# The last image's second LayerNorm and gate logits leave the mixer and run beside the experts' first tile

## What was changed

The first two tiles' rows (images 0 and 1) are loaded at the end of the mixer, into the memory of the input image. The memory that both blocks need is taken from the area that both keep. The pieces `ln2`, `n2`, `t3` and `lg` of the last image are skipped in the mixer, and the experts' block does the same work: moments ahead of `x_lo(0)`, the normed rows after it, the transposes in the middle of the first matmuls of tile 0, the logits after the transposes of tile 1. `route_first` now comes after the VectorE work of tile 0 and after the copy of the logits.

```diff
@@ mixer: program, SyncE
+                    if STAGE.get(name) == "D" and isinstance(s, int) and s == NIMG:
+                        continue
...
                 if not (isinstance(b, int) and b + 1 >= NIMG):
                     load_image(sp, m, x, b + 1)
+                else:
+                    sp.wait_ge(s_xnout, 16 * 2)
+                    for r in range(2):
+                        sp.dma_start(m["xt"][r], m["xd"][r * T:(r + 1) * T, :].rearrange("(m p) w -> p m w", p=P)).then_inc(
+                            m["s_xtile"][r], 16)
@@ experts: SyncE
-            load(0, 0, 0)
             h_tile(0)
-            load(1, 1, T)
             slice_(0)
             h_tile(1)
+            sp.wait_ge(s_nxn, 2)
+            sp.dma_start(rows(m["h_dram"], NTOK - T), m["hout"]).then_inc(s_nout, 16)
+            sp.dma_start(rows(m["xd"], NTOK - T), m["xn"]).then_inc(s_nout, 16)
+            load(2, 0, 2 * T)
             slice_(1)
             sp.dma_start(rt["tile_no"], consts[:, K_TI:K_TI + NX]).then_inc(s_ti, 16)
-            load(2, 0, 2 * T)
+            sp.wait_ge(s_nout, 32)
@@ experts: GpSimd
+            pool.wait_ge(s_nmv, 1)
+            nc.gpsimd.tensor_scalar(m["rs2"], m["mv2"][:, :, 1:2], EPS, None, ALU.add).then_inc(s_neps, 1)
+            pool.wait_ge(s_neps, 1)
+            nc.gpsimd.tensor_tensor(m["rs2"], m["rs2"], m["halfs"].rearrange("p (m o) -> p m o", m=2),
+                                    ALU.pow).then_inc(s_nrs, 1)
+            pool.wait_ge(s_nout, 32)
@@ experts: ScalarE
             x_hi(0, 0)
-            step(0, 0)
+            for n in range(4):
+                silu(0, n)
+                h_hi(0, 0, n)
+                if n == 1:
+                    act.wait_ge(s_nt, 1)
+                    A(m["xnT"], PRE[:, :].rearrange("p (k t) -> p k t", k=KC), ACT.Copy).then_inc(s_ntc, 1)
+            x_hi(1, 1)
@@ experts: VectorE
+            for mt in range(2):
+                v_.bn_stats(m["stat2"][:, mt, :], m["hout"][:, mt, :]).then_inc(s_nst, 1)
+            for mt in range(2):
+                dve.wait_ge(s_nst, mt + 1)
+                last = v_.bn_aggr(m["mv2"][:, mt, :], m["stat2"][:, mt, :])
+            last.then_inc(s_nmv, 1)
             x_lo(0, 0)
+            dve.wait_ge(s_nrs, 1)
+            for mt in range(2):
+                v_.tensor_scalar(m["xn"][:, mt, :], m["hout"][:, mt, :], m["mv2"][:, mt, 0:1], m["rs2"][:, mt, :], ALU.subtract,
+                                 ALU.mult).then_inc(s_nxn, 1)
+            front(0, 0)
+            dve.wait_ge(s_nlg, 1)
+            v_.tensor_copy(m["logits"][:, (NT - 2) * NE:NT * NE], TOT[:, 0:2 * NE]).then_inc(s_nlgc, 1)
+            dve.wait_ge(s_nlgc, 1)
             route_first(nc, dve, rt, m, s_step)
-            front(0, 0)
             route_second(nc, dve, rt, m, s_step, s_diff, s_chosen)
             front(1, 1)
@@ experts: TensorE
             tx(0, 0)
-            l1(0, 0, 0)
+            l1(0, 0, 0, range(0, 2))
+            pe.wait_ge(s_nxn, 2)
+            for k in range(KC):
+                for mt in range(2):
+                    last = nc.tensor.transpose(PRE[:, k * W + mt * P:k * W + (mt + 1) * P], m["xn"][:, mt, k * P:(k + 1) * P],
+                                               m["ident"])
+            last.then_inc(s_nt, 1)
+            l1(0, 0, 0, range(2, 4))
             tx(1, 1)
+            pe.wait_ge(s_ntc, 1)
+            for mt in range(2):
+                for k in range(KC):
+                    last = nc.tensor.matmul(TOT[:, mt * NE:(mt + 1) * NE], m["xnT"][:, k, mt * P:(mt + 1) * P], m["wg"][:, k, :],
+                                            start=k == 0, stop=k == KC - 1, skip_group_check=True)
+            last.then_inc(s_nlg, 1)
             l1(1, 1, 0)
             tx(2, 0)
             pe.wait_ge(s_chosen, 1)
```

More of the change, by code:

```diff
@@ L93, in build @@
         sd = nc.dram_tensor("slot_table", (P * NHALF, 2), F32).ap()
-        keep = Arena([scratch[:, 0:2600]])
+        keep = Arena([scratch[:, 0:8960]])
         ident = keep.take(P, F32)
@@ L104, in build @@
         ones = keep.take(P, F16)
-        rest = scratch[:, 2600:32000]
+        rest = scratch[:, 8960:32000]
         mix = Arena([rest] + [f[:, NEARLY * UNIT:(NE + 1) * UNIT] for f in ff])
@@ L110, in build @@
             pairs=pairs, tile_expert=tile_expert, iota_e=iota_e, tri=tri, ones=ones, ff=ff, psum=psum, rest=rest)
+        kept_memory(keep, m)
         mixer_memory(mix, m)
@@ L115, in build @@
         m["s_lo"] = root.enter_context(nc.semaphore("mixer_weights_lo"))
+        m["s_xtile"] = [root.enter_context(nc.semaphore(f"x_tile_in{r}")) for r in range(2)]
         setup_block(nc, m, x, consts, taps, edge_taps, w_in, w_out, bias_row, d_row, w_gate)
@@ L118, in build, with kept_memory @@
         expert_block(nc, m, consts, w_ffn, out)
+def kept_memory(a, m):
+    small = lambda n: a.take(2 * n, F32).rearrange("p (m n) -> p m n", m=2)
+    m["wg"] = a.take(KC * NE, F32).rearrange("p (k e) -> p k e", k=KC)
+    m["halfs"] = a.take(2, F32)
+    m["ximg"] = a.take(6 * W, F32).rearrange("p (c m w) -> p c m w", c=3, m=2)
+    m["xt"] = [m["ximg"][:, r] for r in range(2)]
+    m["hout"] = a.take(2 * W, F32).rearrange("p (m w) -> p m w", m=2)
+    m["xn"] = a.take(2 * W, F32).rearrange("p (m w) -> p m w", m=2)
+    m["xnT"] = a.take(2 * W, F32).rearrange("p (k t) -> p k t", k=KC)
+    m["stat2"], m["mv2"], m["rs2"] = small(6), small(2), small(1)
 def mixer_memory(a, m):
@@ L130, in mixer_memory @@
     m["d_row"] = a.take(NH, F32)
-    m["wg"] = a.take(KC * NE, F32).rearrange("p (k e) -> p k e", k=KC)
-    m["halfs"] = a.take(2, F32)
     m["edge_taps_hi"] = a.take(4, F16)
     m["zero"] = a.take(W, F32)
-    m["ximg"] = a.take(6 * W, F32).rearrange("p (c m w) -> p c m w", c=3, m=2)
     m["greyf"] = a.take(2 * W, F32).rearrange("p (m w) -> p m w", m=2)
@@ L158, in mixer_memory @@
     m["ogT"] = [a.take(2 * DI, F16).rearrange("p (m c t) -> p m c t", m=2, c=4) for _ in range(2)]
-    m["hout"] = a.take(2 * W, F32).rearrange("p (m w) -> p m w", m=2)
-    m["xn"] = a.take(2 * W, F32).rearrange("p (m w) -> p m w", m=2)
-    m["xnT"] = a.take(2 * W, F32).rearrange("p (k t) -> p k t", k=KC)
     m["stage"] = a.take(NEARLY * UNIT // NIMG, F32)
@@ L164, in mixer_memory @@
     m["stat"], m["mv"], m["rs"] = small(6), small(2), small(1)
-    m["stat2"], m["mv2"], m["rs2"] = small(6), small(2), small(1)
     m["mi"], m["ab"], m["ex"], m["ln"], m["sp"] = small(NM), small(16), small(16), small(16), small(16)
@@ L461, in _ @@
             program(sp, dict(split=grey, w=w, px=px, t3=t3))
-            sp.wait_ge(s_hout, 16 * NIMG)
-            sp.wait_ge(s_xnout, 16 * NIMG)
+            sp.wait_ge(s_hout, 16 * (NIMG - 1))
+            sp.wait_ge(s_xnout, 16 * (NIMG - 1))
             sp.wait_ge(s_xfill, 16 * 5)
@@ L1194, in expert_block @@
         n_splitting = NSPLIT // 2 + 1
-        s_x = [sem(f"x_tile_in{r}") for r in range(2)]
+        s_x = m["s_xtile"]
         s_xg = [sem(f"x_rows_gathered{r}") for r in range(2)]
@@ L1208, in expert_block @@
         s_on = sem("ffn_waits_parted")
+        s_nst, s_nmv, s_neps, s_nrs, s_nxn, s_nt, s_ntc, s_nlg, s_nlgc, s_nout = (sem(n) for n in (
+            "last_stats", "last_mean_var", "last_eps", "last_rstd", "last_xn", "last_xnT_psum", "last_xnT_sbuf",
+            "last_logits_psum", "last_logits_sbuf", "last_rows_stored"))
         a = Arena([m["rest"]])
         pair = lambda ap: ap.rearrange("p (m w) -> p m w", m=2)
-        xt = [pair(a.take(2 * W, F32)) for _ in range(2)]
+        xt = m["xt"]
         xT = [[a.take(KC * T, F16).rearrange("p (k t) -> p k t", k=KC) for _ in range(2)] for _ in range(2)]
@@ L1514, in tx_gathered, with l1 @@
                 transposed(i, r)
-            def l1(i, r, u):
+            def l1(i, r, u, ns=range(4)):
                 wait(pe, s_xl, i + 1)
-                for n in range(4):
+                for n in ns:
                     wait(pe, s_silu, 4 * i + (n - 3))
```

## What the kernel has to compute

```python
h = edge(x)                                             # 16 x 256 x 256
h = h + mixer(layernorm(h), w_in, w_out, dt_bias, D)
u = layernorm(h)                                        # the second LayerNorm
gate_logits = u @ gate_w.T                              # 4096 x 8
gates, idx = top_k(gate_logits, 2); gates = softmax(gates)
out = h + shared_w2(silu(shared_w1(u))) + sum_k gates[k] * w2[idx_k](silu(w1[idx_k](u)))
```

## Where the time went without the edit

| what | us |
| --- | --- |
| median of 3 runs (lowest, highest) | 1299.04 (1298.2, 1299.7) |
| the profiled execution, its own time | 1298.11 |
| span of the profiled execution | 1296.1 |
| PE / VectorE / ScalarE / GpSimd busy | 1170.7 / 797.0 / 697.0 / 492.2 |
| mean granted TensorE clock (1 is full) | 0.935 |
| ScalarE copy of the last image's transposed rows, 128x512 float32 (L581) | 0.60 |
| TensorE, the last image's transposes (L1044) and logits (L1052), granted clock 0.50 | 1.11 and 1.87 |
| VectorE copy of 128x16 logits (L842) | 0.17 |
| VectorE, moments of the last image (L659, L663) | 0.75 and 0.42 |

### One profiled run, no edit

One profiled execution on the slowest core, in us unless ns is written; L12 is line 12 of the kernel. 1 busy time (PEld: TensorE's weight loads), 2 busy tenths in 40 slices (PEclk: granted clock), 3 DMA queues, 4 the chain that ended last, 5 costly groups with the idle time before them and its releaser, 6 DMA issues. The chain is left out here.

```text
span 1296.1 us, 29057 instructions
## 1 busy us (share of the span) xinstructions
PE 1170.7 (90%) x9822; PEld 1005.7 (78%) x9823; DVE 797.0 (61%) x1515; ACT 697.0 (54%) x1288; POOL 492.2 (38%) x531
## 2 busy tenths in 40 slices
PE   2698888898888899888768999999999999999998
PEld 1477777787777777777657899899999999999997
DVE  6578888887888888877837764333333333333332
ACT  2566655666655666655515775444444444444443
POOL 0323434323433333333300775144444444444421
PEclk9888888998888998888958999999999999999999
DMA  5111122221022222011212653123333333332325
GB/s 169 41 58 40 36 74 74 75 73 53 23 70 73 73 73 73 14 60 50 65 45 71 211 190 122 50 41 49 49 49 49 49 49 49 49 49 49 57 42 163
DMA packets 61987, 88.97 MB, mean 69 GB/s; under 512 B 8882, under 2 KB 52578, under 8 KB 61874
## 3 DMA queue, kind: packets, MB, share of 16 engines
q1 hardware_dynamic: 44290, 65.64, 15.8%
q0 software_dynamic: 17072, 20.61, 10.0%
q10 hardware_dynamic: 576, 2.09, 0.5%
HBM read 56.41 MB, written 26.88 MB: 64 GB/s over the span
## 5 line engine op out<-in xcount | busy, mean ns | idle before, releaser
L323 PE MATMUL bank<-scratch,ffn_lo 128*128 128x256 f16 x1008 | 277.6, 275 | 0.0
L1370 ACT ACTIVATE scratch<-bank 128x512 f32<-128x512 f32 x220 | 130.8, 595 | 260.2 <-PE bank L323 245.4
L1416 DVE SCALAR_TENSOR_TENSOR scratch<-scratch 128x512 f16<-128x512 f32 x220 | 152.4, 696 | 171.0 <-ACT scratch L1375 171.0
L321 PE MATMUL bank<-scratch,ffn_hi 128*128 128x256 f16 x880 | 241.3, 274 | 7.0 <-DVE scratch L1409 7.0
L321 PE MATMUL bank<-ffn_hi,scratch 128*128 (+1 forms) x880 | 239.9, 273 | 1.8 <-DVE scratch L1424 1.8
L322 PE MATMUL bank<-scratch,ffn_hi 128*128 128x256 f16 x880 | 241.3, 274 | 0.0
L323 PE MATMUL bank<-ffn_hi,scratch 128*128 (+1 forms) x880 | 239.9, 273 | 0.0
L322 PE MATMUL bank<-ffn_lo,scratch 128*128 (+1 forms) x880 | 239.9, 273 | 0.0
L1337 POOL DMA_INDIRECT h_sum<-scratch x78 | 125.7, 1611 | 206.8 <-DVE scratch L1431 194.9
L321 PE MATMUL bank<-scratch 128*128 128x256 f16 (+3 forms) x512 | 153.6, 311 | 27.1 <-PEq L178 24.1
L322 PE MATMUL bank<-scratch 128*128 128x256 f16 (+3 forms) x512 | 154.1, 309 | 0.0
(11 more groups left out here) (216 smaller groups left out, 2575.3 us busy)
## 6 DMA issues: line engine op xcount, KB each, us to landing
scratch<-in_x SPq DMA_DIRECT2D x16, 768.0 KB, 5.9
scratch<-in_w_ffn SPq DMA_DIRECT2D x16, 640.0 KB
ffn_lo<-in_w_ffn SPq DMA_DIRECT2D x16, 512.0 KB, 5.0
h_sum<-ffn_lo SPq DMA_DIRECT2D x16, 256.0 KB, 4.2
x_rows<-ffn_lo SPq DMA_DIRECT2D x16, 256.0 KB, 4.4
scratch<-x_rows SPq DMA_DIRECT2D x16, 256.0 KB
scratch<-h_sum SPq DMA_DIRECT2D x16, 256.0 KB, 2.9
ffn_hi<-scratch SPq DMA_DIRECT2D x8, 448.0 KB, 6.3
```

Of the source, the lines that this page charges most:

```text
L321: pe.matmul(out, a[0], b[0], start=start, stop=False, skip_group_check=True)
L323: return pe.matmul(out, a[1], b[0], start=False, stop=stop, skip_group_check=True)
L1370: A(hs[n % 2], H[n][:, :], ACT.Silu, scale=inv1).then_inc(s_silu, 1)
L1416: STT(hT[r][1][:, c, :], hs[n % 2].rearrange("p (c t) -> p c t", c=2), S_FH, hT[r][0][:, c, :], ALU.mult, ALU.subtract).then_inc(s_hl, 1)
```

## Measured

The edit saved 0.52% of the run time.

The changed kernel takes 1292.55 us (median of 6 runs, 1290.08 to 1294.69) against 1299.37 us (median of 6, 1296.71 to 1300.87) for the kernel before: a ratio of 0.9948 with a 95% interval of 0.9935 to 0.9961, that is 5.1 to 8.4 us less. The profiled execution took 1292.86 us.

A forecast was written before the change was run, and what follows sets the result against it. A chain of short pieces on all engines was taken to set the time around the border: 9.6 us earlier, less 0.6 and 2.8, leaves 6.2, so 1299.0 - 6.2 = 1292.8 us, range 1290.3 to 1295.6.

The forecast's parts named there:

- The start of the first expert matmul: At the block border: expected near 671.5 us in place of 681.06, 9.6 us earlier.
- the entry to the experts' block with its transposes: After the last residual sum: transposes of tile 0 start about 0.6 us later, the first expert matmul 2.5 us after that.
- The copy of the transposed rows: In ScalarE's chain of tile 0: the added copy costs 0.6 us.
- The added transposes and logits on TensorE: On TensorE around tile 0: they fall mostly into its wait before tile 1.
- The first part of the choice of experts: In VectorE's line after tile 0: no longer hidden, it costs 2.8 us together with the copy of the logits.
- TensorE's lead: At TensorE's second matmul of tile 1: larger lead lost waiting some 4 us instead of 0.89; 6.2 us remain.
- VectorE's line is dense from the choice to the first output: On VectorE from the chosen experts to the first output: unchanged and dense, up to 709.86 us before the change.
- The clock: Over the shortened gap at the border: a clock staying at its full level would give another 1.3 us.
- The way to end slower: Tile 1's wait and split tile 0 keep the clock lower some 15 us, late stores delay loads: 1301 us, slower 0.02.

The follow-up runs named there:

- early load alone: The changed kernel with the last image's LayerNorm, transposes and logits back at the mixer's end, only the two early loads kept: 1296.27 us.
- move alone: The changed kernel without the early loads, the first two tiles loaded at the start of the experts' block: 1295.05 us.
- two other kernels: The changed kernel with the exp of the logit gap behind tile 1 (1287.03 us), or the choice's first part ahead of tile 0's VectorE work (1287.00 us).

## Review

### Why the prediction was right, and where its terms were off

The main cause of the gain: at the end of the mixer the last image's LayerNorm, stores, transposes and logits, the block border and the load of the first tile stood one after the other, 12.67 us from the last residual sum to the first expert matmul, with TensorE busy for only 4.1 of them. The change leaves 2.37 us. 10.30 us go, 3.35 us come back in tile 0 and in the choice of experts, and 7.0 us reach the end. With the early load alone the kernel took 1296.27 us, with the move alone 1295.05, with both 1292.55, against 1299.0 to 1299.4 before: both parts are needed. At the border the move is the larger one (7.49 us by itself, the load 3.14); at the end of the program the runs don't separate them.

- The start of the first expert matmul was forecast 9.6 us sooner and came 10.30 us sooner. The mis-sized term is the entry to the experts' block with its transposes: taken as 3.1 us from the residual sum to the matmul, measured 2.37. The border cost 0.33 us instead of 0.6, and the transposes ran at the full clock, 0.63 us in place of 1.11.
- The copy of the transposed rows in ScalarE's chain of tile 0 was forecast to cost 0.6 us; tile 0 took 0.47 us longer. The size was about right, but in part by luck, because the term left out a second piece. The chain that ended last runs through TensorE, where the last image's transposes stand between the matmuls of tile 0 for 0.44 us. The copy ends at 678.58 us, and the matmuls that the next silu needs as well end at 678.54: the two delays ran side by side, and no run separates them.
- The added transposes and logits on TensorE were said to fall mostly into its wait before tile 1. The logits did: their matmuls take 0.96 us, and the wait left is 1.45 us in place of 2.24. The transposes did not, as just said.
- The first part of the choice of experts, moved behind tile 0 with the copy of the logits, was forecast to cost 2.8 us; the stretch grew by 2.88. With that part put back in front (on zeros in place of the last image's logits) the stretch was 2.75 us shorter.
- TensorE's lead was said to be lost in its wait for VectorE's first output, about 4 us in place of 0.89. It was 3.55 us, and everything behind the first output takes what it took before (586.20 against 586.24 us).
- "VectorE's line is dense from the choice to the first output" was wrong as a description, though it did no harm to the sum, since nothing in that line changed: it idles 2.57 us behind the exp of the logit gap, a table load of 1.28 us and tile 1's silu on ScalarE. With the exp behind tile 1 the same stretch took 2.66 us less. The Trainium skill (ScalarE: Activation LUTs, What ACT_TABLE_LOAD costs) gives about 1283 ns for the load and about 1380 ns for a drain that goes with it. The trace bears out the first (1.28 us) and not the second: the exp ends 0.02 us before the load starts (687.85 + 0.23, then 688.10), and the silu starts 0.01 us after the load's end (688.10 + 1.28, then 689.39).
- The clock: 1.3 us more were said to be had if it stayed at its full level (2.4 GHz) over the shortened gap. In the changed kernel's own profile it fell to 0.50 (1.2 GHz) for the first 2.8 us of expert matmuls. In two other kernels, with the same mixer and the same TensorE code up to there, it stayed at 1.00, and tile 0 was 1.35 us shorter.
- The way to end slower, a lower clock after the longer wait at tile 1 and late stores, did not come about. The granted clock did sag to 0.79 between 704 and 712 us, behind the 3.55 us wait, but the next start on TensorE waits for VectorE: from the second matmul of tile 1 to the first of tile 3 it takes 7.22 us before and after (710.01 to 717.23, 704.95 to 712.17). Slower matmuls only shortened that wait, from 1.81 to 0.15 us.

Forecast 6.2 us and 1292.8 us, measured 6.8 us and 1292.55 us (the second set of runs of the kernel before lay 0.3 us higher than the first). The border's gain, forecast too small, accounts for 0.7 us of the 0.8 by which the trace's 6.99 us exceed the forecast. That the total came within 0.3 us is partly luck: the medians' difference is known only as 5.1 to 8.4 us.

What stays open: why the clock stayed up in tile 0 in two executions and not in the changed kernel's. The code ahead of the pause is the same, yet the clock had risen at another point of it: 0.9 us before the mixer's last matmul ended in the changed kernel, 1.4 and 1.2 us before in the other two. With one profile of each kernel it can't be said whether the difference belongs to the kernels or to the execution.

### What to carry to other kernels

A tail of small dependent pieces at the end of a stage, with a border and a load behind it, can give back up to its whole length on the path (here 10.3 of 12.7 us, of which 7.0 reached the end); move the work that the next stage doesn't need at once, and prefetch what it does. Then follow the moved work to where it lands: here more than a quarter of what the border gave went to 2.75 us of VectorE work that had been hidden and no longer was, and a further 2.66 us sat in a transcendental of another table set queued ahead of the main chain. The reader who has marks that both traces share should add up stretches between them rather than compare whole spans.

### What the runs showed of the hardware that was not expected

- The mixer's length varied from 665.73 to 670.28 us over six executions, both ends with the same mixer program, as much as most differences studied here. The 586 us behind the first output, with TensorE busy nearly all the time (560.2 of 566.0 us in the kernel before, from 730 us on), agreed within 0.09 us (586.15 to 586.24).
- The border between two blocks costs little: 0.33 us from VectorE's last operation to TensorE's first in the next block, in the changed kernel (670.28 to 670.61) and with the load alone (674.96 to 675.29).
- The length of a pause did not decide here whether the granted clock fell. With the exp moved, the mixer's matmuls ended at 666.83 us, the experts' began at 669.93, TensorE did only 0.63 us of transposes in between, and the clock was 1.00 throughout (666.9 to 672 us). In the changed kernel the same pause (669.55 to 672.65 us) ended at 0.50: the clock fell at 672.0 us, 2.5 us after the mixer's last matmul, as it did in the kernel before. With the load alone it stayed at 1.00 through 4.0 us without any work on TensorE (667.53 to 671.53 us) and fell at 672.4 us, 4.8 us after the last matmul. The clock had risen at different points ahead of the pause: 0.9 us before the last matmul's end where it fell after 2.5 us, 2.0 us before it with the load alone, 1.4 us before it with the exp moved. No run varied that by itself. TensorE with the load alone (stretch, its length, busy, granted clock, DMA share, GB/s):

```profile
666.26:668.26 2.00, 1.27 (x12) 1.00 0.00 0
668.26:670.26 2.00, 0.00 (x0) 1.00 0.00 0
670.26:672.26 2.00, 0.66 (x4) 1.00 0.00 0
```
